# Joining the hardware transfers of two groups in a graph-network kernel

## The edit

Transfers of a group are joined for the groups 2k and 2k+1, each on one of two semaphores in place of four: the sources of the search (now issued two groups ahead in the program of SyncE), the write of y to the table (once both groups are there), the edge attributes, and in pass C the rows of y and the softmax weights. The copy of x goes in pieces of 2048 rows, on every fourth group, in place of 1024 rows on every second. Group 48 stays by itself. The write of the gathered rows (`keep_xs`), the gathers and the scatters stay as they are.

```diff
+def over_pair(eng, signal, n, each=16):
+    if n < 0:
+        return
+    eng.wait_ge(signal[n // 2 % 2], each * (n // 4 + 1))
...
-        PIECE = 8 * P
+        PIECE = 16 * P
...
                 def src_a(n):
-                    over(sp, a_reach, n - SLOTS)
-                    sp.dma_start(aux[0:KT, n % SLOTS, :].bitcast(I32),
-                                 src[:, n * GE:(n + 1) * GE].broadcast_to([KT, GE])).then_inc(a_src[n % SLOTS], 16)
+                    if n % 2:
+                        return
+                    u, end = n % SLOTS, min(n + 2, G)
+                    over(sp, a_reach, end - 1 - SLOTS)
+                    sp.dma_start(aux[0:KT, u:u + end - n, :].rearrange("p u k -> p (u k)").bitcast(I32),
+                                 src[:, n * GE:end * GE].broadcast_to([KT, (end - n) * GE])
+                                 ).then_inc(a_src[n // 2 % 2], 16)
...
                 def copy_a(n):
-                    if n % 2 == 0:
-                        copy_piece(n // 2)
+                    if n % 4 == 0:
+                        copy_piece(n // 4)
                 def spill(n):
+                    if n % 2 == 0 and n < LAST:
+                        return
+                    first = n // 2 * 2
                     over(sp, a_y, n)
-                    over(sp, a_spilled, n - SLOTS, 16)
-                    sp.dma_start(table_rows(0, n), by_tile(segment(n))).then_inc(a_spilled[n % SLOTS], 16)
-                in_order(G, [(2, keep_xs), (0, src_a), (2, copy_a), (9, spill)])
+                    over_pair(sp, a_spilled, n - SLOTS)
+                    sp.dma_start(table_pair(first, n + 1), by_group(big[:, first * GE:(n + 1) * GE])
+                                 ).then_inc(a_spilled[n // 2 % 2], 16)
+                in_order(G, [(2, keep_xs), (-2, src_a), (0, flags_a), (2, copy_a), (9, spill)])
...
                 def ea_b(n):
+                    m = mirrored(n)
+                    if m % 2:
+                        return
+                    u, end = m % SLOTS, min(m + 2, G)
+                    over(sp, b_first, mirrored(m + SLOTS), 2)
...
-                in_order(G, [(0, ea_b), (SLOTS, copy_b)])
+                in_order(G, [(-1, ea_b), (SLOTS, copy_b)])
...
                 def y_c(n):
-                    over(sp, c_out, n - SLOTS)
-                    sp.dma_start(by_tile(xd[:, n % SLOTS, :]), table_rows(0, n)).then_inc(c_y[n % SLOTS], 16)
+                    if n % 2:
+                        return
+                    u, end = n % SLOTS, min(n + 2, G)
+                    over(sp, c_out, end - 1 - SLOTS)
+                    sp.dma_start(xd[:, u:u + end - n, :], table_pair(n, end)).then_inc(c_y[n // 2 % 2], 16)
...
                 def spread_in(n):
-                    if n - SLOTS >= EARLY:
-                        over(sp, c_wm, n - SLOTS)
+                    if n % 2:
+                        return
+                    end = min(n + 2, G)
+                    tiles = (end - n) * TPG
+                    if end - 1 - SLOTS >= EARLY:
+                        over(sp, c_wm, end - 1 - SLOTS)
...
             def reach_a(n):
-                over(dve, a_src, n, 16)
+                over_pair(dve, a_src, n)
```

More of the change, by code:

```diff
@@ L102, in ring, with pair_ring, all_pairs_over @@
             return [sem(f"{name}{u}") for u in range(SLOTS)]
+        def pair_ring(name):
+            return [sem(f"{name}{u}") for u in range(2)]
+        def all_pairs_over(eng, signal):
+            over_pair(eng, signal, LAST - 2)
+            over_pair(eng, signal, LAST)
         def all_over(eng, signal, each=1):
@@ L244, in gnn_kernel @@
         u_first = sem("u_first")
-        a_src = ring("a_src")
+        a_src = pair_ring("a_src")
         a_gathered = ring("a_gathered")
@@ L260, in gnn_kernel @@
         a_y = sem("a_y")
-        a_spilled = ring("a_spilled")
+        a_spilled = pair_ring("a_spilled")
         a_links_y = sem("a_links_y")
@@ L266, in gnn_kernel @@
         s_ones_row = sem("s_ones_row")
-        b_ea = ring("b_ea")
+        b_ea = pair_ring("b_ea")
         b_gathered = ring("b_gathered")
@@ L294, in gnn_kernel @@
         c_wide = sem("c_wide")
-        c_spread = ring("c_spread")
-        c_y = ring("c_y")
+        c_spread = pair_ring("c_spread")
+        c_y = pair_ring("c_y")
         c_third = sem("c_third")
@@ L319, in by_tile, with table_pair, by_group @@
             return a.rearrange("p (j c) -> p j c", c=C)
+        def table_pair(n, end):
+            return table[n * GE:end * GE, :].rearrange("(g p j) c -> p g (j c)", p=P, j=TPG)
+        def by_group(a):
+            return a.rearrange("p (g k) -> p g k", k=GE)
         def table_rows(first, n):
@@ L361, in flags_in, with copy_x @@
                                  ).then_inc(s_flags, 16)
-                def copy_x(first, rows_):
-                    sp.dma_start(out[first:first + rows_, :].rearrange("(a b) c -> a (b c)", a=16),
-                                 x[first:first + rows_, :].rearrange("(a b) c -> a (b c)", a=16)
+                def copy_x(first, rows_, parts):
+                    sp.dma_start(out[first:first + rows_, :].rearrange("(a b) c -> a (b c)", a=parts),
+                                 x[first:first + rows_, :].rearrange("(a b) c -> a (b c)", a=parts)
                                  ).then_inc(s_copy, 16)
@@ L369, in copy_piece, with flags_a @@
                     if i < PIECES:
-                        copy_x(i * PIECE, PIECE)
+                        copy_x(i * PIECE, PIECE, 32)
                     elif i == PIECES:
-                        copy_x(PIECES * PIECE, N - PIECES * PIECE)
+                        copy_x(PIECES * PIECE, N - PIECES * PIECE, 16)
                 def src_a(n):
-                    over(sp, a_reach, n - SLOTS)
-                    sp.dma_start(aux[0:KT, n % SLOTS, :].bitcast(I32),
-                                 src[:, n * GE:(n + 1) * GE].broadcast_to([KT, GE])).then_inc(a_src[n % SLOTS], 16)
+                    if n % 2:
[5 more added lines that the diff above has]
+                                 ).then_inc(a_src[n // 2 % 2], 16)
+                def flags_a(n):
                     if n == 0:
@@ L397, in phases @@
-                in_order(G, [(2, keep_xs), (0, src_a), (2, copy_a), (9, spill)])
+                    over_pair(sp, a_spilled, n - SLOTS)
+                    sp.dma_start(table_pair(first, n + 1), by_group(big[:, first * GE:(n + 1) * GE])
+                                 ).then_inc(a_spilled[n // 2 % 2], 16)
+                in_order(G, [(2, keep_xs), (-2, src_a), (0, flags_a), (2, copy_a), (9, spill)])
                 def ea_b(n):
[L400 to L403, removed]
+                    m = mirrored(n)
[3 more added lines that the diff above has]
+                    over(sp, b_first, mirrored(m + SLOTS), 2)
+                    sp.dma_start(aux[0:DE, u:u + end - m, :].rearrange("p u k -> p (u k)"),
+                                 eaT[:, m * GE:end * GE]).then_inc(b_ea[n // 2 % 2], 16)
@@ L405, in copy_b @@
                 def copy_b(n):
-                    if n % 2 == 0:
-                        copy_piece(G // 2 + 1 + n // 2)
+                    if n % 4 == 0:
+                        copy_piece(G // 4 + 1 + n // 4)
                 all_over(sp, a_reach)
-                in_order(G, [(0, ea_b), (SLOTS, copy_b)])
+                in_order(G, [(-1, ea_b), (SLOTS, copy_b)])
                 def y_c(n):
-                    over(sp, c_out, n - SLOTS)
-                    sp.dma_start(by_tile(xd[:, n % SLOTS, :]), table_rows(0, n)).then_inc(c_y[n % SLOTS], 16)
+                    if n % 2:
[3 more added lines that the diff above has]
+                    sp.dma_start(xd[:, u:u + end - n, :], table_pair(n, end)).then_inc(c_y[n // 2 % 2], 16)
@@ L416, in phases @@
                 all_over(sp, a_normed)
                 all_over(sp, a_copied)
-                all_over(sp, a_spilled, 16)
+                all_pairs_over(sp, a_spilled)
                 in_order(EARLY, [(0, y_c)])
@@ L426, in spread_in @@
                 def spread_in(n):
-                    if n - SLOTS >= EARLY:
-                        over(sp, c_wm, n - SLOTS)
-                    sp.dma_start(spread(n).rearrange("p (j c) -> p j c", c=P),
-                                 exps_dram[n * TPG:(n + 1) * TPG, :].rearrange("(o j) c -> o j c", o=1)
-                                 .broadcast_to([P, TPG, P])).then_inc(c_spread[n % SLOTS], 16)
+                    if n % 2:
[4 more added lines that the diff above has]
+                        over(sp, c_wm, end - 1 - SLOTS)
+                    sp.dma_start(xn[:, n // 2 % 2, 0:tiles * P].rearrange("p (j c) -> p j c", c=P),
+                                 exps_dram[n * TPG:end * TPG, :].rearrange("(o j) c -> o j c", o=1)
+                                 .broadcast_to([P, tiles, P])).then_inc(c_spread[n // 2 % 2], 16)
                 for n in range(EARLY, G):
@@ L551, in _ @@
             all_over(pool, a_kept, 16)
```

(14 more changed lines are left out.)

## The computation

```python
h = relu(layernorm(x))                                   # layer 0
msg = concat([h[dst], h[src] - h[dst]]) @ W0 + b0
x = x + relu(segment_max(msg, dst, N))                   # 0 for nodes without edges
h = relu(layernorm(x))                                   # layer 1
att = concat([proj(h)[src], proj(h)[dst], edge_proj(edge_attr)]) @ W_att + b_att
alpha = softmax(att, axis=0)                             # over all edges
m = gelu(concat([h[src], h[dst], edge_attr]) @ W_m1 + b_m1)
m = gelu(m @ W_m2 + b_m2) @ W_m3 + b_m3
out = x.at[dst].add(alpha * m)
```

## The kernel as it stood

| What | Value |
|---|---|
| Time, median of 3 runs (lowest to highest) | 1067.77 us (1066.46 to 1068.85) |
| The profiled execution: own time, span | 1068.27 us, 1066.6 us |
| GpSimd (POOL) busy | 755.8 us, 71% |
| VectorE (DVE) busy | 750.4 us, 70% |
| TensorE (PE) busy, mean granted clock | 672.2 us, 63%, 0.784 |
| ScalarE (ACT) busy | 421.8 us, 40% |
| Hardware queue of SyncE (q1): packets, data, share of the 16 engines | 40006, 96.47 MB, 28.9% |
| GpSimd's queue (q0): the same | 25088, 47.56 MB, 17.5% |

### One profiled run, no edit

How to read it: one execution, slowest core, us unless ns; L and a number is a source line. 1 busy time by engine, 2 the same in 40 slices (tenths; PEclk the granted TensorE clock), 3 DMA queues, 4 the chain that set the end, 5 groups by cost and what they waited for, 6 DMA issues and landing times.

```text
span 1066.6 us, 13373 instructions
## 1 busy us (share of the span) xinstructions
PE 672.2 (63%) x3369; PEld 449.6 (42%) x3369; DVE 750.4 (70%) x2587; ACT 421.8 (40%) x1239; POOL 755.8 (71%) x796
## 2 busy tenths in 40 slices
PE   2255655665665657566459999999996545555530
PEld 1133333433333334343248888888873222222210
DVE  3467787787787777779988888888848555555540
ACT  2134366465466466466447555555552000000000
POOL 6777777777777777775377777777705777777775
PEclk9977687678877677878769999999999665556655
DMA  5735545546545545545324444444424444444520
GB/s 150 236 111 161 152 131 173 148 135 170 148 140 167 146 141 163 153 142 157 97 78 135 121 137 139 120 137 133 128 83 138 136 132 136 137 141 141 162 73 33
DMA packets 65316, 145.53 MB, mean 136 GB/s; under 512 B 18266, under 2 KB 19281, under 8 KB 64326
## 3 DMA queue, kind: packets, MB, share of 16 engines
q1 hardware_dynamic: 40006, 96.47, 28.9%
q0 software_dynamic: 25088, 47.56, 17.5%
q10 hardware_dynamic: 144, 0.63, 0.2%
HBM read 109.80 MB, written 64.26 MB: 163 GB/s over the span
## 4 chain that ended last, share of the span: by engine, by line
POOL 30%; DVE 26%; issue 18%; DMA 16%; PE 8%; SPq 1%; ACT 0%; POOLq 0%; DVEq 0%; ACTq 0%
POOL out_dram L570 14%; POOL xd L490 9%; DMA aux<-in_src_dram 8%; POOL xs L490 7%; DVE xn L736 7%; DVE bst L682 5%; DMA xd<-in_x_dram,idx_dst 4%; PE bank L1001 4%; DMA out_dram<-aux,idx_out 3%; DVE hd L898 3%; DVE run L777 2%; DVE newton L693 1%; PE bank L1113 1%; DVE big L783 1%; PE bank L1114 1%
## 5 line engine op out<-in xcount | busy, mean ns | idle before, releaser
L570 POOL DMA_INDIRECT out_dram<-aux,idx_out x196 | 192.6, 983 | 93.8 <-issue 55.1
L490 POOL DMA_INDIRECT xs<-table,idx_y x196 | 186.1, 950 | 73.3 <-issue 56.0
L490 POOL DMA_INDIRECT xs<-in_x_dram,idx_src x192 | 183.3, 955 | 58.5 <-issue 53.3
L490 POOL DMA_INDIRECT xd<-in_x_dram,idx_dst x192 | 182.2, 949 | 58.5 <-issue 56.4
L1051 PE MATMUL bank<-hs,wp 128*128 128x512 f32 x98 | 80.9, 921 | 146.1 <-DVE run L777 139.6
L1160 PE MATMUL bank<-big,wp 128*128 128x512 f32 x98 | 82.9, 943 | 96.3 <-DVE bank L964 95.8
L1001 PE MATMUL bank<-ident,xn 128*128 128x128 f32 x588 | 94.3, 303 | 78.2 <-DVE xn L736 76.4
L1001 PEld LDWEIGHTS bank<-ident,xn 128*128 128x128 f32 x588 | 76.0, 157 | 118.0 <-DVE xn L736 104.7
L736 DVE TENSOR_SCALAR xn<-xs,mean,rstd 128x128 f32<-128x128 f32 x392 | 110.6, 360 | 1.9
L980 DVE SCALAR_TENSOR_TENSOR aux<-bank,sm,xd 128x512 f32<-128x512 f32 x49 | 36.7, 748 | 104.9 <-DMA out_dram<-aux,idx_out 104.7
L1224 ACT ACTIVATE bank<-bank,wp 128x512 f32<-128x512 f32 x49 | 32.5, 663 | 189.2 <-PE bank L1052 189.2
(11 more groups left out here) (139 smaller groups left out, 1421.7 us busy)
## 6 DMA issues: line engine op xcount, KB each, us to landing
out_dram<-in_x_dram SPq DMA_DIRECT2D x48, 512.0 KB
table<-xs SPq DMA_DIRECT2D x49, 256.0 KB, 2.3
table<-big SPq DMA_DIRECT2D x49, 256.0 KB, 4.5
xd<-table SPq DMA_DIRECT2D x49, 256.0 KB, 2.7
xn<-exps_dram SPq DMA_DIRECT2D x45, 256.0 KB, 3.4
aux<-in_src_dram SPq DMA_DIRECT2D x49, 200.0 KB
aux<-in_eaT_dram SPq DMA_DIRECT2D x49, 128.0 KB, 2.8
xs<-table,idx_y POOLq DMA_INDIRECT x196
```

What stands on the lines that cost most here:

```text
L490: pool.indirect_dma_start(tile(buf, u, j), None, source, bass.IndirectOffsetOnAxis(ap=index[:, c:c + 1], axis=0)).then_inc(done[u], 16)
L570: pool.indirect_dma_start(out, bass.IndirectOffsetOnAxis(ap=idx_out[:, c:c + 1], axis=0), tile(aux, u, j), None, bounds_check=last_row, oo ...
```

## A guess before measuring

GpSimd's issue of indirect transfers was taken to bound all three passes; with only the joints left to change, the sum was some 0.7 us less, no measurable difference: 1067.0 us, range 1063.5 to 1070.5 us.

## On the chip

Run time went up by 0.98%.

The changed kernel takes 1078.82 us (median of 7 runs, 1075.70 to 1081.21) against 1068.27 us for the kernel before beside it (8 runs). The ratio is 1.0098, with a 95% interval from 1.0082 to 1.0115: about 10.5 us slower. The profiled execution took 1079.65 us, its span is 1078.0 us.

What follows compares the result with a forecast made beforehand.

Steps and rivals of the forecast that it cites:

- The step that failed: All three passes: GpSimd's issue of indirect transfers bounds them, about 0.95 to 0.98 us each with a 0.3 us gap.
- The slower way that was named: Last write of y delayed 2 to 3 us unabsorbed, gathers slightly stretched: about 1071 us; slower by over 0.2% had chance 0.16.
- The joint from pass A to pass B: VectorE starts the last group perhaps 0.7 us sooner; y's write lands 1 us later, mostly absorbed.
- the 110 us wait for the sources: Pass A: most of VectorE's 110.8 us wait over 49 groups should go, but it is slack.
- can't issue faster: Pass A: no gather waited for VectorE beyond the usual 0.3 us gap, so removing its wait gains no issue speed.
- the other joined transfers: Edge attributes, rows of y and softmax weights: not named as a wait of GpSimd anywhere.
- The joint ahead of pass C: Before pass C: the 34.4 us are the end of pass B and the softmax and don't change.

## Afterwards

### Why the prediction was wrong

The kernel became 10.5 us slower (1078.82 against 1068.27 us), where no measurable difference and 1067.0 us (1063.5 to 1070.5) had been forecast.

**The main cause is the copy of x in 1 MB pieces on every fourth group in place of 512 KB on every second.** In pass B gathered rows landed late behind such a piece: the last packet of the latest gather ended 4.5 us after GpSimd's instruction, against 3.0 us before. VectorE, which from 560 to 770 us never waited for them before, stood 6.6 us in six waits, TensorE waited 8.1 us more for normalised rows, and pass B's gathers went from 247.5 to 255.7 us from first to last. With the copy alone put back the kernel took 1071.60 us and pass B 247.6 us; with the larger copy alone put into the kernel before it took 1080.05 us.

**The step that failed** was to take GpSimd's issue of indirect transfers as the one bound of all three passes, and so to look for effects only at the joints between them. The copy, for which nothing waits until the end of pass B, was put at nothing without a reason, and a stage where GpSimd never waits was read as a stage with reserve. Pass B has hardly any: GpSimd needs about 5.0 us for a group, and the loop of VectorE and TensorE 5.04 us, with TensorE busy for 199.7 of 203 us. A delay of the order of 1 us is still absorbed (with copy and sources put back VectorE waited up to 1.0 us for rows, and pass B took 247.4 us); one of 1.7 us was passed on to TensorE as 1.96 us and to GpSimd as 2.20 us, and TensorE's granted clock then stood at half for 3.4 us, some 1.7 us more by an estimate. That little reserve could be read before: TensorE's 63% is an average over the three passes, and the chain of waits in pass B ran through VectorE and TensorE although GpSimd was saturated. The waits of the kernel before showed who was late, not how near the others were to being late.

**The slower way that was named** put 2 to 3 us on the last write of y and some stretching of the gathers, about 1071 us. The write was harmless: GpSimd waited 11.5 us for it against 10.9, and the joint from pass A to pass B went from 25.3 to 24.6 us. So larger bursts were seen as a danger, but in the wrong place: they met pass B's gathers, whose instructions did not get longer (185.1 against 186.1 us in sum); the gaps between them did. A stretching of instructions came only in pass A, and by another way.

**The joint from pass A to pass B** came out at the forecast's 0.7 us less, but not by its parts: VectorE finishing 0.7 us sooner and the write landing 1 us later, mostly absorbed, had been assumed; GpSimd's wait for VectorE there shrank by 1.4 us (11.7 to 10.3) and that for the write grew by 0.6. That the sum agrees is luck.

**Pass A** was right in its main point: the 110 us wait for the sources was slack, and it turned into 107.0 us of waiting for gathered rows. But "can't issue faster" left out that it can issue slower: pass A's gather instructions got 2.4 us longer in sum (367.9 against 365.5 us), at the same gaps between them. The longer ones are those beside VectorE's comparison for the search, which falls elsewhere once the sources come early: they took 1018 ns against 961 before, all others 949 to 950 ns. With copy and sources both put back, this was gone, and the kernel came to 1.0008 times the kernel before. How the comparison lengthens a gather is argued, not shown. The Trainium skill, "SBUF — State Buffer", section "SBUF: two separate sides", says that VectorE in a two-port mode locks GpSimd out of a shared port while it writes descriptors; that would fit the gathers that took up to 0.18 us longer beside a comparison, but no run shows in which mode the comparison runs.

**Pass C and the other joined transfers** were rightly taken as neutral: pass C's scatters took 251.0 us in both. The joint ahead of pass C, forecast not to change, grew from 35.4 to 36.9 us; it lay between 36.2 and 36.9 us in the experiments too, also with copy and sources put back. From pass B's last normalisation to the first scatter all seven kernels took 22.7 us, so the difference is how far that normalisation trailed the last gather (11.7 us before, 13.3 after); why it did stays unexplained.

**Open** is how the copy's harm divides between the length of its packets and the size of its burst. The same burst as two transfers with 32 KB packets gave 1074.88 us, as one with 8 KB packets 1075.29 us, each about half-way between the changed kernel and the one with the copy put back (1071.60 us). A part of the differences is likely TensorE's clock: from 562 to 765 us of the profiled executions it fell once in the changed kernel, once with the two transfers, three times with the larger copy alone put into the kernel before, and never with 8 KB packets.

### What to carry to other kernels

A background transfer that nobody waits for still shares the DMA engines with those that set the pace, so its size and rhythm belong in the forecast: many small pieces, spread evenly, can be better than few large ones, as here. Before a stage is called safe because its busiest engine is saturated and waits for nothing, look at how much reserve the loop behind it has, and read the busy shares by stage; where two loops take nearly the same time for a group, a landing that is later than the little reserve adds to the end. And a long wait is worth removing only where the engine that waits sets the pace; here it came back under another name.

### What the runs showed of the hardware

Copying 32 runs of 32 KB that are neighbours in DRAM went out as 16 packets of 64 KB, so the shape in the code didn't set the length of the packets; runs ordered so that neighbours in the transfer are not neighbours in memory kept their 8 KB.

The Trainium skill, "DMA: Bandwidth & Descriptors", section "Rules for kernel authors", advises 128 partitions and at least 1 MiB per transfer for the highest bandwidth. The traces of this copy from DRAM to DRAM show no gain in the rate: a 64 KB packet took 2.73 us and a 32 KB packet 1.38 us, about 24 GB/s for an engine in both. The slices of 300 against 180 GB/s say how much of a slice a piece fills. The kernel with the larger pieces alone was 1.0087 times as long: here the measurement decides against the larger piece.

A gather instruction of GpSimd took 0.944 us at the median, and its mean in pass A moved between 949 and 968 ns (the gathers by `dst`) for the same transfers, with the place of the sources' loads, at unchanged gaps between the instructions. The gathers that got longer overlapped VectorE's comparison of 0.48 us (1018 ns on average in the changed kernel); in turn a comparison took up to 645 ns there, and 705 ns in the kernel before, where its median is 486.

TensorE's granted clock was 1.00 from 562 to 765 us in the kernel before. In the changed kernel it was 0.50 from 589.1 to 592.4 us, after TensorE had stood idle for 1.96 us; a wait of 3.0 us in pass B with 8 KB packets was followed by no such fall.
